# A graph-attention kernel whose empty gather lanes read the row of their own lane number instead of row 0

**Profile.** How to read it: one execution, slowest core, us unless ns; L and a number is a source line. 1 busy time by engine, 2 the same in 40 slices (tenths; PEclk the granted TensorE clock), 3 DMA queues, 4 the chain that set the end, 5 groups by cost and what they waited for, 6 DMA issues and landing times. The chain is left out here.

```text
span 5640.8 us, 97078 instructions
## 1 busy us (share of the span) xinstructions
PE 4769.3 (85%) x21330; PEld 2694.1 (48%) x21330; DVE 4044.6 (72%) x14496; ACT 2429.3 (43%) x6691; POOL 4006.1 (71%) x4498
## 2 busy tenths in 40 slices
PE   6878888868888888888888866898988888888887
PEld 4532222323333333333333324666666666666665
DVE  6679999878888888888888854555555555555553
ACT  2248888723343343333334331434334343343343
POOL 2258998757777777777777747777777777777771
PEclk9999999989999999999999987989889999999998
DMA  2200000068888888888888875555555555555564
GB/s 75 63 19 1 0 0 1 0 176 245 243 243 243 243 243 242 244 243 242 245 243 242 241 142 161 139 140 137 140 138 139 139 137 140 138 138 140 139 127 44
DMA packets 326827, 847.76 MB, mean 150 GB/s; under 512 B 70389, under 2 KB 100391, under 8 KB 326411
## 3 DMA queue, kind: packets, MB, share of 16 engines
q0 software_dynamic: 219136, 683.92, 44.7%
q1 hardware_dynamic: 104795, 158.18, 9.4%
q10 hardware_dynamic: 2480, 0.79, 0.1%
HBM read 816.28 MB, written 26.36 MB: 149 GB/s over the span
## 5 line engine op out<-in xcount | busy, mean ns | idle before, releaser
L1102 POOL DMA_INDIRECT out_rows<-table,shared_node_of x1712 | 1635.4, 955 | 578.4 <-issue 485.9
L1102 POOL DMA_INDIRECT heads_rows<-table,shared_node_of x1712 | 1621.2, 947 | 561.5 <-issue 509.8
L1288 PE MATMUL heads_banks<-heads_rows,heads_hot 128*128 128x512 f32 x3424 | 1729.4, 631 | 180.8 <-DVE heads_rows L1159 178.6
L1288 PE MATMUL out_banks<-out_rows,out_hot 128*128 128x256 f32 x3424 | 1206.1, 441 | 216.9 <-DVE out_hot L1163 214.4
L1159 DVE TENSOR_TENSOR heads_rows<-heads_rows,heads_ps_k 128x512 f32<-128x512 f32 x1712 | 1155.8, 676 | 1.0
L1235 ACT ACTIVATE sums<-heads_banks x856 | 513.5, 600 | 1335.6 <-PE heads_banks L1288 1335.2
L1288 PEld LDWEIGHTS heads_banks<-heads_rows,heads_hot 128*128 128x128 f32 x3424 | 587.8, 193 | 685.1 <-issue 462.9
L1235 ACT ACTIVATE late_sums<-out_banks x856 | 323.8, 383 | 1359.0 <-PE out_banks L1288 1355.0
L1288 PEld LDWEIGHTS out_banks<-out_rows,out_hot 128*128 128x128 f32 x3424 | 620.4, 207 | 429.2 <-DVE out_hot L1163 197.2
L569 POOL TENSOR_SCALAR sort_plain_lane<-sort_lanes_h,sort_place 125x128 f16<-125x128 f16 x990 | 664.1, 681 | 98.3 <-ACT sort_by_lane L852 72.1
L963 PE MATMUL sort_ps_a<-sort_by_tile,sort_by_lane 125*128 125x367 f16 x1650 | 536.0, 327 | 83.8 <-DVE sort_by_tile L739 20.9
(11 more groups left out here) (350 smaller groups left out, 6006.5 us busy)
## 6 DMA issues: line engine op xcount, KB each, us to landing
heads_lanes<-lane_rows SPq DMA_DIRECT2D x214, 256.0 KB
out_lanes<-lane_rows SPq DMA_DIRECT2D x214, 256.0 KB, 3.6
heads_rows<-table,shared_node_of POOLq DMA_INDIRECT x1712
out_rows<-table,shared_node_of POOLq DMA_INDIRECT x1712
table<-proj_rows SPq DMA_DIRECT2D x50, 253.9 KB
table<-mid_rows SPq DMA_DIRECT2D x50, 127.0 KB
sort_member<-in_x SPq DMA_DIRECT2D x5, 1250.0 KB
moe_x_raw<-in_x SPq DMA_DIRECT2D x50, 125.0 KB
```

What stands on the lines that cost most here:

```text
L1102: nc.gpsimd.indirect_dma_start(out=rows[:, g % RING, j, :], out_offset=None, in_=table[:, :], in_offset=bass.IndirectOffsetOnAxis(ap=node_ ...
L1288: ins = nc.tensor.matmul(banks[:, bass.ds(info[r], width)], hot[:, g % HOTS, j, :], rows[:, g % RING, j, 0:width], start=False, stop=True, ...
```

**Starting point.**

- median of 3 executions: 5641.85 us (5638.8 to 5647.44)
- the profiled execution: 5642.56 us, span from first to last instruction 5640.8 us
- mean granted TensorE clock: 0.941
- busy share of the span: PE 85%, PEld 48%, DVE 72%, ACT 43%, POOL 71%
- sort and first projection: 0 to about 1170 us
- first layer's gathers issued: 1169.9 to 3322.2 us
- second layer's gathers issued: 3373.5 to 5536.0 us

**Task.**

```python
def _gat_layer(x, src, dst, W, b, a, g, beta, N, concat):
    h = x @ W.T + b
    score = (h @ a[:d])[src] + (h @ a[d:])[dst]
    e = jnp.exp(-jax.nn.leaky_relu(score, ALPHA))
    h_prime = jax.ops.segment_sum(e[:, None] * h[dst], src, num_segments=N)
    ...                                  # normalised, scaled, elu
x = x + gnn(layernorm(x))                # 8 heads of 64, then one head of 256
x = x + moe(layernorm(x))                # 8 experts, top 2, 256 -> 256 -> 256
```

**Patch.** One instruction in the sort, issued twice (for two halves of the columns), gets a second operation. `k["iota_p"]` is a column that holds the number of each partition, 0 to 127. For a lane without an edge the maximum of 0 and its lane number is the lane number; for one with an edge `final_i` is at least 131072, and the maximum changes nothing. From there `node_of` becomes the lane number instead of 0, while the two fields above bit 9 stay 0, so `local_of` and `step_info` are as before. The gathers of both layers then read rows 0 to 127 of `table` in empty lanes, lane p the row p, where all read row 0.

```diff
             for half, ps in enumerate((ps_a, ps_b)):
                 seq.mark(nc.vector.tensor_scalar(final_i[:, 2 * half * QUARTER:2 * (half + 1) * QUARTER].rearrange("p (q t) -> p q t", q=2),
-                                                 ps[:, :, 0:QUARTER], 16.0, None, ALU.mult))
+                                                 ps[:, :, 0:QUARTER], 16.0, k["iota_p"][:, :], ALU.mult, ALU.max))
             seq.wait()
```

**Effect.** The kernel now needs 0.93% less time.

| | before | after |
|---|---|---|
| median of 4 executions | 5640.33 us | 5588.24 us (5585.75 to 5590.98) |
| ratio, 95% interval | | 0.9907 (0.9894 to 0.992) |
| profiled span | 5640.8 us | 5584.0 us |
| first to last L1288 matmul, first layer | 1186.4 to 3352.1 = 2165.7 us | 1182.7 to 3327.4 = 2144.7 us |
| the same, second layer | 3389.6 to 5579.6 = 2190.0 us | 3364.8 to 5522.7 = 2157.9 us |

The changed kernel is 52 us faster, and its median of 5588 us stands beside a forecast of 5587. The profiled spans differ by 56.8 us: 21.0 and 32.1 of them lie inside the two layers, and 3.7 ahead of the first matmul of the first, in the sort.

What follows compares the result with a forecast made beforehand. POOL's issue was taken to bound both layers up to the tails, where reads of one row queue. Gains of 0 + 0 + 23 + 32.5 = 55.5 us off 5642.56 gave 5587 us, range 5575 to 5607.

Steps and rivals of the forecast that it cites:

- Pace: Gathers of both layers: POOL's issue, about 1.25 us per step, sets the pace up to the tail.
- The cost: Gather queue in the tails: reads of one row queue at 13.8 ns each, 1.77 us per step, whatever the row length.
- The added operation: Sort: the second operation in two instructions of 1.09 us was taken as 0, at most 2 us.
- Blocks: Empty lanes inside the blocks: landings some 3 us late once a block, made good before the ring fills; taken as 0.
- Rival C: Blocks: late landings there also cost PE time never made good, so 20 us more gain, 5567 us; chance 0.07.
- First tail: First layer's 50 steps without edges: last matmul 23 us earlier (20 to 25), with 12 to 17 steps left to drain.
- Second tail: Second layer's 50 steps without edges: last matmul 32.5 us earlier (30 to 35), with 11 to 15 steps left to drain.
- The store's wait of 12.22 us: Second tail: DVE's wait for a store of results should shrink to nothing with the queue free; included in the 32.5 us.
- The rest moved as a whole: After each layer's last matmul: 21.4 us to the next stage's first gather and 61.2 us to the end stay unchanged.
- The price that no row showed: Queue cost of a step on rows 0 to 127: near scattered rows' 0.92 and 0.52 us, so full gain.
- The clock: Tails: granted at 0.89 and 0.81 against 0.97 and 0.94 before them; without stalls it could run at either.
- Rival A: Tail gathers: neighbouring rows still meet somewhere; 5610 us at doubled packet time, or 5615 at 1.5 us per step; chance 0.08.

Runs made afterwards that it cites:

- mid_row0: Changed kernel, but steps 800 to 849, which carry edges, read row 0 in all lanes; ratio 0.9974 to the kernel before.
- short_lane: Changed kernel with 1,664 steps per layer instead of 1,712; ratio 0.9747 to the kernel before.
- row77: Kernel before, but all empty lanes read row 77 instead of row 0; ratio 1.0011.
- two_rows: Kernel before, but empty lanes read row 0 or 1 by the parity of the lane; ratio 0.9942 (0.9872 to 1.0012).
- tail_row0: Kernel before, but empty lanes inside the blocks read the row of their lane number, the 50 tail steps still row 0; ratio 0.9996.
- blocks_row0: Kernel before, but the 50 tail steps read the row of their lane number, empty lanes inside the blocks still row 0; ratio 0.9925.
- short_row0: Kernel before, empty lanes on row 0, with 1,664 steps per layer instead of 1,712; ratio 0.9768 to the kernel before.
- spread: Kernel before, but empty lane p reads row 7p, rows 0 to 889; ratio 0.9912 (0.9874 to 0.995).

**Why the prediction was right, point by point.**

**Pace.** POOL's 1.25 us held in both layers, in every kernel of 1,712 steps whose empty lanes read 2 rows or more, to the last step, but for mid_row0 behind its 50 steps of one row. short_lane suggests how near the second bound is: with 3% fewer steps PE begins to tell.

**The cost.** "A read of one row, 1.77 us / 128 = 13.8 ns, whatever its length": row77 shows that it is not row 0's, the two layers that the length does not matter, and the kernels with 4 to 16 rows that it goes with the number of reads of one row. The price is a little lower than said: the 1.77 us per step are the rate at which steps land, and the queue's packets account for 1.62 of it. That half the reads cost half is borne out by two_rows only on the average of its second tail, and not in its first.

**The added operation.** The instruction went from 1.09 to 1.15 us:

```profile
L760 DVE TENSOR_SCALAR sort_member<-sort_ps_a,const_iota_p x1: 1151/1151/1151, 1131.4 to 1131.4; 128x896 int32<-128x896 f32 x1
```

**Blocks.** Taken at 0, measured at 4 to 5 us by three pairs (before and tail_row0, after and blocks_row0, short_row0 and short_lane). The sums have the same sign in each, but the size is that of the scatter, so a gain of a few us is possible and not resolved. Rival C's 20 us is out. (Its size was also worked out wrongly: a third of 38.7 + 33.2 = 71.9 us is 24, not 20.)

**First tail.** 23 us forecast. From step 1662 to the last matmul it is 3327.4 - 3246.4 = 81.0 us against 102.1, so 21.1. PE was 19.5 us behind the last gather, 2 us more than the 17.7 of the forecast (3329 - 3311.3). The steps left were in the range of 12 to 17: DVE passed its last landing at 3312.9 and 28 matmuls, 14 steps, followed. They took 15 us, 1.08 us per step instead of 0.96, with three of `project_out`'s own groups of matmuls between them.

**Second tail.** 32.5 us forecast. 5522.7 - 5443.1 = 79.6 against 112.0, so 32.4. That this is the forecast to 0.1 us is partly luck, since two errors cancel. PE was not 13 steps behind at the last gather but 18 (36 matmuls start from 5505.0 on), and 15 to 16 were left at 5507.8, the upper end of the 11 to 15 or just above. They went at about 1.0 us each where 1.12 was taken, with the clock granted at 1.00 in 5507.8:5523; the rate of 1.12 came from a stretch of before (5560.5:5581) at 0.87. The store's wait of 12.22 us is gone: in the same stretch of the changed kernel DVE's waits are

```profile
DVE out_score L1148 <- DMA out_rows<-table,shared_node_of: 11.3, 6, 2.5
DVE moe_result L1711 <- PE moe_ps_y L1818: 4.5, 2, 3.2
```

**The rest moved as a whole.** From the first layer's last matmul to the second's first gather 3348.7 - 3327.4 = 21.3 us (21.4 forecast), from the last matmul to the end 61.3 (61.2).

**The price that no row showed** was full gain, as taken: 0.91 and 0.49 us of queue per step for rows 0 to 127, against 0.92 and 0.52 for scattered ones. The sum in the two tails is 53.5 us where 55.5 was forecast.

**The clock**, called the loosest part, rose with the stalls gone: 1.00 and 0.89 in the windows of the tails shown above, against 0.89 and 0.81 before. The forecast left this out of its sum, and no run separates what it is worth.

**Rival A's reading of the pitch.** The Trainium skill's rule on row pitch ("DMA: Bandwidth & Descriptors", "Latency and other measured facts"), read as one on small pitches, would have given 5610. With that reading the trace disagrees: a pitch of 1,040 and 2,080 bytes cost the gathers nothing beside scattered rows, and seven times that (spread) gained nothing. On large powers of two no run here says anything.

**What to carry to other kernels.**

Padding has an address too. Lanes that carry nothing should not all read one row: at 128 reads of one row a step took 1.77 us, where POOL's 1.25 would do, and four rows would have been enough. What such a cost is worth depends on where it stands: 27 empty tiles spread over a layer were hidden by a ring of 24 steps but for a few us; 50 in a row were hidden neither at the end nor in the middle, and the store and the loads of lanes were late beside them. And where the total scatters by 0.5%, compare the stretch that the change touches.

**What the runs showed of the hardware that was not expected.**

128 reads of one row by one gather occupy the queue for about 13 ns each, however long the row is (1,040 or 2,080 bytes), and the loss is gone at 32 reads per row. It looks like reads that queue for each other; what they would queue at is not shown. Nor is it shown for other transfers: SP's loads of the lanes also read one row of 2,048 bytes 128 times, and in the changed kernel their packets took 84 ns at the median, nearly in proportion to the 161 ns of a gather's packet of 4,160 bytes. Their starts were spread over about 2 us. While a gather reads one row the DMA engines count as busy (0.96 at 90 GB/s in the earlier trace rows, where 0.52 went with 138), so their busy share is no measure of what they move. The start of the first layer's matmuls moved by 33 us between the traces (1182.7 to 1215.4), with the two layers behind it steady within 8 us for kernels that gather alike; the cause was not looked for.
